# Edge weights of the gated steps put on ScalarE instead of VectorE, in a four-layer graph network

### What does this kernel compute?

```python
def _gru_cell(m, h, w_ih, w_hh, b_ih, b_hh):
    gi = m @ w_ih.T + b_ih
    gh = h @ w_hh.T + b_hh
    gi_r, gi_z, gi_n = jnp.split(gi, 3, axis=-1)
    gh_r, gh_z, gh_n = jnp.split(gh, 3, axis=-1)
    r = jax.nn.sigmoid(gi_r + gh_r)
    z = jax.nn.sigmoid(gi_z + gh_z)
    n = jnp.tanh(gi_n + r * gh_n)
    return (1.0 - z) * n + z * h
...
for i in range(NUM_STEPS):
    m = h @ W[i]
    msg = edge_weight[:, None] * m[src]
    agg = jax.ops.segment_sum(msg, dst, num_segments=n_nodes)
    h = _gru_cell(agg, h, w_ih, w_hh, b_ih, b_hh)
return h
...
x = _layernorm(x + _L3_gnn_ref(x, edge_index, edge_weight, ...), axis=-1)
```

### What does the change do?

The multiply by the edge weights leaves DVE, where one instruction did 128x512 values with the weights broadcast, and becomes four 128x128 copies with a scale on ACT, between `outs` and `scales` of the same iteration. ACT's iterations begin one earlier. The line `out_there`, which ACT and DVE both raised, is split in two (`copied_out` and `skipped`), and its waiters wait for the one that they need.

```diff
@@ -2320,10 +2320,10 @@
         h_turned, h_copied = [Line(g, n, fresh) for n in ("h_turned", "h_copied")]
         scaled, a_turned, summed, i_prod, pre_there = [Line(g, n, cells) for n in (
             "msgs_scaled", "a_turned", "a_summed", "i_product", "pre_there")]
-        r_prod, z_prod, n_prod, r_there, z_there, gated_there, new_there, diff_there, mixed_there, h_there, back, \
-            out_there = [Line(g, n, order) for n in (
+        r_prod, z_prod, n_prod, r_there, z_there, gated_there, new_there, diff_there, mixed_there, h_there, back = [Line(g, n, order) for n in (
                 "r_product", "z_product", "n_product", "r_there", "z_there", "gated_there", "new_there", "diff_there",
-                "mixed_there", "h_new_there", "back_there", "out_there")]
+                "mixed_there", "h_new_there", "back_there")]
+        copied_out, skipped = Line(g, "rows_copied_out", kept), Line(g, "skip_added", normed)
         stats_there, mv_there, var_there, out_scaled = [Line(g, n, normed) for n in (
             "ln_stats_there", "ln_mv_there", "ln_var_there", "ln_scaled")]
         rstd_there, shift_there = [Line(g, n, groups and [m[-1] for m in groups]) for n in ("ln_rstd", "ln_shift")]
@@ -2342,6 +2342,10 @@
                 rows_stored.back(eng, item, OUT)
             elif not item.slot:
                 out_stored.back(eng, item, NORMED)
+
+        def out_there(item):
+
+            return skipped if item.final else copied_out
 
         def state(item):
             return slot_h[:, item.t, :] if item.slot else node_h[:, nodes.index(item) % H_IN, :]
@@ -2498,7 +2502,8 @@
                     if item is None:
                         return
                     h_there.this(pe, item)
-                    out_there.back(pe, item, 2)
+                    if item.n >= 2:
+                        out_there(order[item.n - 2]).this(pe, order[item.n - 2])
                     of = new_state(item)
                     for j in range(NJ):
                         last = nc.tensor.transpose(back_ps[:, item.n % 2, j * D:(j + 1) * D], of[:, j * P:(j + 1) * P],
@@ -2548,7 +2553,18 @@
                         return
                     back.this(act, item)
                     row_buf_free(act, item)
-                    out_there.inc(nc.scalar.copy(row_buf(item), back_ps[:, item.n % 2]), item)
+                    copied_out.inc(nc.scalar.copy(row_buf(item), back_ps[:, item.n % 2]), item)
+
+                def scale_msgs(item):
+                    if item is None or not item.slot:
+                        return
+                    msgs_there.this(act, item)
+                    rows = msgs[:, msgs_there.at(item) % MSGS]
+                    for j in range(NJ):
+                        b = item.t * NJ + j
+                        last = nc.scalar.activation(rows[:, j, :], rows[:, j, :], ACT.Copy,
+                                                    scale=slots.weight[:, b:b + 1])
+                    scaled.inc(last, item)
 
                 def scales(time):
                     for item in scale_time.get(time, []):
@@ -2562,25 +2578,17 @@
                                                         scale=rstd[:, n % 2, m, j:j + 1])
                         out_scaled.inc(last, item)
 
-                for time in times(-1, tail):
+                for time in times(-2, tail):
                     gate_n(at(time - 1))
                     gate_r(at(time))
                     copies(at(time + 1))
                     gate_z(at(time))
                     outs(at(time - 3))
+                    scale_msgs(at(time + 2))
                     scales(time)
 
             @block.vector
             def _(v):
-                def scale_msgs(item):
-                    if item is None or not item.slot:
-                        return
-                    msgs_there.this(v, item)
-                    rows = msgs[:, msgs_there.at(item) % MSGS]
-                    weight = slots.weight[:, item.t * NJ:(item.t + 1) * NJ]
-                    scaled.inc(nc.vector.tensor_tensor(rows, rows, weight.unsqueeze(2).to_broadcast([P, NJ, D]),
-                                                       ALU.mult), item)
-
                 def sum_msgs(item):
                     if item is None or not item.slot:
                         return
@@ -2648,13 +2656,13 @@
                     back.this(v, item)
                     (slot_x_back if item.slot else rows_there).this(v, item)
                     row_buf_free(v, item)
-                    out_there.inc(nc.vector.tensor_tensor(row_buf(item), flat(residual(item)), back_ps[:, item.n % 2],
+                    skipped.inc(nc.vector.tensor_tensor(row_buf(item), flat(residual(item)), back_ps[:, item.n % 2],
                                                           ALU.add), item)
 
                 def moments(item):
                     if item is None or not item.final:
                         return
-                    out_there.this(v, item)
+                    skipped.this(v, item)
                     s = stats_there.at(item) % 4
                     rows = row_buf(item)
                     for j in range(NJ):
@@ -2689,7 +2697,6 @@
                     spreads(at(time - 4))
                     add(at(time - 1))
                     moments(at(time - 3))
-                    scale_msgs(at(time + 2))
                     averages(at(time - 3))
                     gated(at(time))
                     pre(at(time))
```

More of the change, by code:

```diff
@@ L2404, in load_rows @@
                             before = rows_in_items[p - IN]
-                            (out_there if before.final else h_turned).this(sp, before)
+                            (skipped if before.final else h_turned).this(sp, before)
                         rows_there.inc(sp.dma_start(flat(residual(item)), rows_of(g.x3, item)), item)
@@ L2409, in load_rows @@
                         if before.final:
-                            out_there.this(sp, before)
+                            skipped.this(sp, before)
                         else:
@@ L2430, in keep_rows @@
                     if item is not None and not item.final:
-                        out_there.this(sp, item)
+                        copied_out.this(sp, item)
                         if not item.slot and item.t == TILES - 1:
@@ L2769, in gru_pass @@
                      pre_there, r_prod, z_prod, n_prod, r_there, z_there, gated_there, new_there, diff_there,
-                     mixed_there, h_there, back, out_there, stats_there, mv_there, var_there, out_scaled, rstd_there,
+                     mixed_there, h_there, back, copied_out, skipped, stats_there, mv_there, var_there, out_scaled, rstd_there,
                      shift_there):
```

### What does the profiler show before the change?

The page is one execution under the profiler, slowest core; times in us unless marked ns, Lnnn a source line. Parts: engine busy times, 40 slices in busy tenths (PEclk is TensorE's granted clock), DMA queues, the critical chain, the costliest instruction groups (busy, mean ns, idle before and its releaser), DMA issues. The chain is left out here.

```text
span 9013.8 us, 103898 instructions
## 1 busy us (share of the span) xinstructions
PE 4996.8 (55%) x19115; PEld 3416.6 (38%) x19115; DVE 4954.5 (55%) x18195; ACT 2964.6 (33%) x6054; POOL 5082.6 (56%) x5084
## 2 busy tenths in 40 slices
PE   6545551009666444444433843830089988888664
PEld 5444440006566333333433532520045544433332
DVE  3756661004577221224557337359967777878755
ACT  3022220001355101113420100148856655555422
POOL 0035554767677776776776556555566632221577
PEclk9977775555677555555555555555599999999887
DMA  7133342222588111117741231235556654454322
GB/s 212 37 120 116 116 116 89 53 54 78 135 202 197 29 22 20 22 27 194 164 112 43 70 105 44 69 122 191 187 180 204 201 172 159 158 158 140 116 74 63
DMA packets 773325, 1030.43 MB, mean 114 GB/s; under 512 B 214814, under 2 KB 417523, under 8 KB 772294
## 3 DMA queue, kind: packets, MB, share of 16 engines
q1 hardware_dynamic: 549558, 766.04, 26.9%
q0 software_dynamic: 138560, 158.70, 9.8%
q10 hardware_dynamic: 84944, 103.00, 3.6%
HBM read 567.39 MB, written 472.53 MB: 115 GB/s over the span
## 5 line engine op out<-in xcount | busy, mean ns | idle before, releaser
L1012 PE MATMUL pass_sum_ps<-pass_sums,pass_carry 1*128 1x129 f32 (+2 forms) x1960 | 739.8, 479 | 47.7 <-ACT pass_sums L1028 47.7
L999 PE MATMUL pass_sum_ps<-pass_scaled,pass_same 128*128 128x136 f32 (+1 forms) x784 | 278.4, 474 | 870.9 <-DVE pass_carry L983 697.8
L1028 ACT COPY pass_sums<-pass_sum_ps 128x129 f32<-128x129 f32 (+2 forms) x980 | 241.4, 246 | 1561.6 <-PE pass_sum_ps L1012 1535.7
L999 PE MATMUL pass_sum_ps<-pass_rowbuf,pass_same 128*128 128x129 f32 (+1 forms) x1176 | 420.2, 475 | 430.0 <-DMA pass_rowbuf<-hid_a,pass_stage_gather 286.4
L2487 PE MATMUL pass_gate_ps<-pass_node_h,w_hid 128*128 128x512 f32 x1176 | 613.6, 648 | 42.2 <-ACT pass_new L2520 42.2
L481 PE MATMUL pass_look_ps<-pass_hist_sb,pass_oh_t 98*125 98x256 f32 x1600 | 444.9, 427 | 342.3 <-DVE pass_junk_lo L525 341.9
L1298 ACT ACTIVATE pass_x_sb<-pass_y,pass_ln_shift,pass_ln_rstd 128x128 f32<-128x128 f32 x1176 | 482.5, 480 | 443.6 <-POOL pass_ln_shift L1290 437.7
L2708 POOL DMA_INDIRECT pass_msgs<-h,slot_ref x392 | 406.6, 1037 | 321.7 <-PE pass_turn_ps L1245 165.1
L1012 PEld LDWEIGHTS pass_sum_ps<-pass_sums,pass_carry 1*128 1x128 f32 x1960 | 487.6, 308 | 242.5 <-issue 118.8
L579 POOL DMA_INDIRECT rec_dst<-pass_rec_stage,pass_place x200 | 238.6, 1193 | 588.0 <-issue 316.0
L934 POOL DMA_INDIRECT agg_dst<-pass_sums,pass_stage_scatter x392 | 409.7, 1045 | 267.7 <-issue 138.3
(11 more groups left out here) (285 smaller groups left out, 15305.2 us busy)
## 6 DMA issues: line engine op xcount, KB each, us to landing
h<-pass_rows_out SPq DMA_DIRECT2D x294, 256.0 KB
pass_agg<-agg_dst SPq DMA_DIRECT2D x196, 272.0 KB
pass_xin<-in_x_dram SPq DMA_DIRECT2D x196, 256.0 KB
x<-pass_x_sb ACTq DMA_DIRECT2D x196, 256.0 KB
pass_xin<-x SPq DMA_DIRECT2D x196, 256.0 KB
pass_rows_in<-x SPq DMA_DIRECT2D x196, 256.0 KB
h_turned<-pass_node_new SPq DMA_DIRECT2D x196, 256.0 KB
pass_node_h<-h_turned SPq DMA_DIRECT2D x196, 256.0 KB
```

The lines of the kernel that those rows point to most:

```text
L999: nc.tensor.matmul(sum_ps[:, u, 0:wide], same[:, half, u, :], scaled[:, half, u, 0:wide], start=True, stop=False)
L1012: ins = nc.tensor.matmul(sum_ps[:, u, 0:wide], carry[0:1, half, u, :], prev, start=False, stop=True)
L1028: ins = nc.scalar.copy(sums[:, half, u, 0:wide], sum_ps[:, u, 0:wide])
```

### How fast was the old version?

| what | before |
|---|---|
| median of 3 runs | 9023.05 us |
| the profiled execution's own time | 9015.5 us |
| its span in the profile | 9013.8 us |
| PE busy | 4996.8 us (55%) |
| DVE busy | 4954.5 us (55%) |
| ACT busy | 2964.6 us (33%) |
| POOL busy | 5082.6 us (56%) |
| weight multiply on DVE (L2581) | 147 times, 679 ns mean, 99.9 us |
| scaling by ACT in the layer norm, 128x128 (L2560, pass_y) | 392 times, 493 ns mean |

### What happened to the run time?

The kernel now needs 0.65% more time.

The changed kernel takes 9079.42 us (median of 4 runs, 9075.28 to 9080.92), the kernel before 9019.77 us (4 runs, 9011.87 to 9029.77). The ratio is 1.0065, 95% interval 1.0047 to 1.0082: the change costs about 60 us.

A forecast was written before the change was run, and what follows sets the result against it. The prediction took PE to bound step 0, DVE with the tanh's round trip step 1, and POOL the last slots. Losses of 64 + 10 + 0 sum to 74 us; it forecast 9095 us, range 9045 to 9160.

The forecast's parts named there:

- the terms of steps 0 and 1: Predicted losses: 64 us in step 0 from PE waiting for weights, and 10 us in step 1 from a later tanh.
- Step 0 is bound by PE: In step 0, PE is busy 199.08 of 200 us and DVE 156.31, so relieving DVE brings nothing.
- PE's wait grows by 1.3 us a slot tile: In step 0, weights end near 6905.4 instead of just in time; 49 tiles times 1.3 us is 64 us lost.
- ACT cannot do the weights sooner: In step 0, ACT reaches the weights only behind z, which waits for PE, so PE can't run ahead.
- Step 1 gains about 0.3 us: Step 1 tiles gain 0.3 us, or lose 1.4 beside a layer-norm scaling; about 28 us lost, 10 counted.
- The last slots, bound by POOL: In the last slots POOL is bound, busy 156.45 of 200 us plus 0.3 us issue gaps; nothing counted.
- The risk of a lower TensorE clock: New PE stalls might lower the TensorE clock and add to the loss; no size or separate chance given.
- The other outcome that the prediction named, 8964 us: ACT copies early, PE loses nothing, DVE returns 0.6 us in 98 tiles of steps 1 and 2; faster over 0.2%: 0.08.

### Why was the prediction right, and where it was off?

The main cause of the outcome is that in step 0, where PE is the bound engine, the weights now come too late for it. PE's wait at each slot tile rose from 0.30 to 1.13 us, the group of three tiles from 13.65 to 14.48 us, and over its 49 slot tiles step 0 grew by 38.3 us (from 670.2 to 708.5) of the 60 us measured. With ACT doing the weights in step 0 alone the kernel took 9062.49 us, 38 us over the 9024.13 us that the kernel before took in 25 runs; with the same ACT instructions one iteration earlier it took 9025.65 us, and PE did not wait at all.

The prediction was 9095 us, 72 us more than the 9023.05 us known then (its terms add up to 74); measured were 9079.42, 60 us more. The time came near in part because errors cancelled: the terms of steps 0 and 1 were 26 and 8 us too large, and against them stand the 8.8 us of the last slots and the about 10 us outside these stages, for which the prediction had nothing.

- Step 0 is bound by PE, and relief of DVE brings nothing there: right. With ACT's multiply put ahead of its copy out, PE's wait fell by 0.48 us and the group became shorter by 0.49 us, although DVE's wait for the tanh stayed as it was (1.37 us in the change, 1.40 us there).
- PE's wait grows by 1.3 us a slot tile, 64 us in all: the mechanism was right and the size was off; it grew by 0.83 us, 38.3 us in all. Two terms were too large. The four copies were taken at the 1.65 us of the layer-norm scaling and took 1.29. And they were let start at the end of the copy out (0.59 us after its start), while ACT begins the next instruction 0.47 us after it. The two are 0.36 + 0.12 = 0.48 us, which is what 1.3 exceeds 0.83 by. The copies are the shorter; they read only a scale from SBUF, the layer norm's a scale and a bias: one copy took 406 ns in the median, one scaling 493 ns in the mean. That this operand is the reason is argued. The Trainium skill, "ScalarE: Activation LUTs", section "What ACT_TABLE_LOAD costs", gives 93 ns for each such operand and the same 93 ns of overlap between successive instructions. The trace agrees nearly: one copy of 0.41 us and three more in 0.88, 0.29 us each, against one scaling of 0.49 and three more in 1.17, 0.39 each, so 0.10 us for the operand and an overlap of 0.10 to 0.12.
- ACT cannot do the weights sooner, as it comes to them behind z, the sigmoid that waits for PE: right for the order that the change gives. It is not a limit of ACT: with the same copies made one iteration earlier the weights were ready 3.4 us ahead of PE.
- Step 1 gains about 0.3 us where ACT has room and loses 1.4 us where a layer-norm scaling shares the iteration, 10 us lost in net: right in kind. The groups of five tiles split into two sorts as foretold, from 24.1 to 24.4 us before to 23.5 to 23.8 us and to 24.9 us. The loss of the bad sort was half of what was reckoned (0.5 to 0.8 us, against 1.4), the gain of the good one about twice (0.6 us, against 0.3), and the net was 2.3 us. The good sort gained all of DVE's 0.6 us, since the four copies took 1.3 us and not 1.65 and so fitted in ahead of the tanh, which still waited 0.15 us for DVE. DVE's relief of 27.6 us in the 800 us from 7500 on was matched by 28.7 us more of waiting for the tanh.
- The last slots, bound by POOL, gain or lose nothing: this step failed. They lost 8.8 us (500.2 to 509.0). That POOL binds them was right, but its own work was taken as fixed, and its gathers of step 2 grew from 1040 to 1082 ns in the mean; 8.6 us of the 8.8 are gathers of this stage. With ACT multiplying in steps 1 and 2 alone this loss was there (508.9 us), and with DVE multiplying in step 2 it was not (500.7 us).
- The risk of a lower TensorE clock after the new stalls did not come true: the granted clock stayed at 1.00 in step 0, and from 7500 to 8300 us, in step 1, it was 0.96 where it had been 0.94.
- The other outcome that the prediction named, 8964 us, needed both that PE lose nothing and that DVE's 0.6 us count in steps 1 and 2. With the weights one iteration earlier the first half held and even 15.5 us came in, but the second did not: 14.6 us were lost in those steps.

The Trainium skill, "Perfetto Trace Analysis", section "Optimizing Scalar/DVE Operations", says that moving some work to ScalarE may make sense if DVE is saturated. The traces agree with the condition: in step 0 DVE was not saturated, busy 156 of 200 us with PE at 199, and the move paid nothing there.

### What carries over to other kernels?

Before work is moved off a busy engine, ask in each stage which engine is bound, and whether the moved result is one that this engine takes just in time; a wait of 0.3 us ahead of a fully busy engine says that it is. Work put at the end of an in-order engine's iteration inherits every wait of that iteration, so a result that is needed in the next one may have to be made an iteration sooner. An engine that gets lighter but stands in a loop with the one that got heavier may only wait longer, and one that runs without pause can still be slowed through the timing of its neighbours.

### What did the runs show of the hardware that was not expected?

- POOL's issue of an indirect gather is not of fixed length: the same instruction took 0.94 to 1.50 us, and the mean of step 2 went from 1040 to 1082 ns by moving a multiply from DVE to ACT, neither of which the gathers wait for by a semaphore. The length goes with the start: 58 gathers of step 2, of the two kernels together, that started 0.01 to 0.15 us behind the start of DVE's blend, a multiply of 128x512 f32 with both inputs in SBUF, took 1.34 to 1.50 us and ended 1.48 to 1.55 us after the blend's start. Right behind the start of DVE instructions other than this and the subtraction ahead of it, whose inputs are in SBUF as well, none took over 1.18 us.
- Four successive ACT instructions of 128x128 took 1.29 us with a scale read from SBUF and 1.66 us with a scale and a bias.
- A stall of 1.13 us in each 14.48 us left the granted TensorE clock at 1.00 throughout step 0, as it was before.
